# Attention weighting in batches of four probability tiles, with three value tiles made a few steps earlier

## What was changed

A batch no longer falls in the steps with m mod 8 of 3, 4, 6 and 0. In each step with m divisible by four two batches now follow each other, on tiles m - 4 to m - 1. Of the four value tiles of a group, tiles 0, 1 and 2 are made in its own steps 13, 14 and 15 and tile 3 in step 2 of the next group; the wait that guards their bank moves from step 15 to step 13.

```diff
@@ -506,14 +506,15 @@
 
                         if 1 <= G and G + 1 < NG and i < 2:
                             key_stats(G + 1, range(2 * i, 2 * i + 2))
-                        if i == GT - 1 and G < NG:
+                        if i == GT - 3 and G < NG:
                             if G + 2 < NG:
                                 pe.wait_ge(ph["k_ready"], G + 3)
                             else:
                                 out_read(outputs(G)[1])
-                            value(G, 0)
-                        if i < TT - 1 and 1 <= G <= NG:
-                            value(G - 1, i + 1)
+                        if i >= GT - 3 and G < NG:
+                            value(G, i - (GT - 3))
+                        if i == 2 and 1 <= G <= NG:
+                            value(G - 1, TT - 1)
                         if i == TT and 1 <= G <= NG:
                             pe.wait_ge(ph["v_ready"], G)
                             pe.wait_ge(ph["shift"], G)
@@ -597,10 +598,8 @@
                         if n + 2 < NS:
                             score(n + 2)
                         if m >= 2:
-                            late = m % PAIR
-                            if late == 3 and m < NS:
-                                weigh(m - 3)
-                            elif late in (0, 4, 6):
+                            if m % 4 == 0:
+                                weigh(m - 4)
                                 weigh(m - 2)
                         projections(G, i)
                         if n < NS:
```

## The program it belongs to

```python
q, k, v = (proj(Wq, bq), proj(Wk, bk), proj(Wv, bv))
scores = jnp.einsum('bhqd,bhkd->bhqk', q, k) / math.sqrt(hd)
truth_penalty = jax.nn.sigmoid(truth_gate) * (jnp.linalg.norm(k, axis=-1, keepdims=True) * 0.01)
logp = jax.nn.log_softmax(scores, axis=-1)
entropy = -jnp.sum(jnp.exp(logp) * logp, axis=-1, keepdims=True)
...
mean_score = scores.mean(axis=-1, keepdims=True)
...
smoothness = -jnp.abs(scores[..., 1:] - scores[..., :-1]).mean(axis=-1, keepdims=True)
...
scores = scores - truth_penalty + balance_adjustment + order_bonus + justice_adjustment + harmony_smooth
attn = jax.nn.softmax(scores, axis=-1)
out = jnp.einsum('bhqk,bhkd->bhqd', attn, v)
out = out.transpose(0, 2, 1, 3).reshape(B, S, D)
return out @ Wo.T + bo
```

## Baseline

| | before |
|---|---|
| time, median of 3 | 1574.76 us (1570.96 to 1575.75) |
| profiled execution, its own time | 1575.31 us |
| its span | 1573.2 us |
| TensorE (PE) busy | 1472.1 us, 94% |
| VectorE (DVE) busy | 1055.5 us, 67% |
| ScalarE (ACT) busy | 782.1 us, 50% |
| GpSimd (POOL) busy | 481.6 us, 31% |
| mean granted TensorE clock | 0.973 |

### One profiled run, no edit

The page is one execution under the profiler, slowest core; times in us unless marked ns, Lnnn a source line. Parts: engine busy times, 40 slices in busy tenths (PEclk is TensorE's granted clock), DMA queues, the critical chain, the costliest instruction groups (busy, mean ns, idle before and its releaser), DMA issues. The chain is left out here.

```text
span 1573.2 us, 20487 instructions
## 1 busy us (share of the span) xinstructions
PE 1472.1 (94%) x6816; PEld 1019.0 (65%) x6816; DVE 1055.5 (67%) x2012; ACT 782.1 (50%) x1679; POOL 481.6 (31%) x522
## 2 busy tenths in 40 slices
PE   5799999999999999889999997899999969999998
PEld 3455545555555555268888885677777748888886
DVE  6778888888888887235454546678787854545444
ACT  2668887888877878412122124555555521221210
POOL 0566667666663321100110104323232320101010
PEclk9789999999999999999999998999999989999999
DMA  8877776676666440070000002000000014000000
GB/s 264 114 136 115 116 127 102 108 135 109 109 109 112 62 61 1 27 306 23 1 1 0 1 1 67 14 1 1 1 1 1 1 46 201 28 1 27 1 27 27
DMA packets 64407, 101.70 MB, mean 65 GB/s; under 512 B 5524, under 2 KB 26780, under 8 KB 64304
## 3 DMA queue, kind: packets, MB, share of 16 engines
q1 hardware_dynamic: 64304, 100.40, 31.0%
HBM read 48.59 MB, written 13.63 MB: 40 GB/s over the span
## 5 line engine op out<-in xcount | busy, mean ns | idle before, releaser
L1140 PE MATMUL bank<-ffn_nH,ffn_wf 128*128 128x512 f32 x768 | 301.4, 392 | 13.4 <-DMA ffn_wf<-ffn_q 13.4
L1140 PE MATMUL bank<-ffn_nL,ffn_wf 128*128 128x512 f32 x768 | 300.7, 392 | 0.0
L1199 ACT ACTIVATE ffn_h<-bank,col 128x512 f32<-128x512 f32 x96 | 66.2, 690 | 408.7 <-PE bank L1140 408.7
L1230 DVE SCALAR_TENSOR_TENSOR ffn_h<-bank,col,ffn_h 128x512 f32<-128x512 f32 x96 | 72.0, 750 | 272.6 <-PE bank L1140 272.6
L715 ACT ACTIVATE att_PT<-bank,coef 128x512 f32<-128x512 f32 x256 | 174.7, 684 | 68.2 <-PE bank L476 67.1
L1087 POOL TENSOR_TENSOR X<-X,ffn_N 128x512 f32<-128x512 f32 x28 | 35.4, 1293 | 558.7 <-DVE ffn_N L1220 558.7
L910 DVE SCALAR_TENSOR_TENSOR att_E<-bank,att_nmax,att_E 128x512 f32<-128x512 f32 x256 | 189.5, 740 | 4.5 <-ACT att_E L673 4.0
L673 ACT ACTIVATE att_E<-bank,att_nmax 128x512 f32<-128x512 f32 x256 | 175.3, 685 | 7.4 <-DVE att_nmax L798 7.2
L460 PE MATMUL bank<-att_Ds,att_Qs 96*128 96x512 f32 x256 | 170.9, 668 | 7.0 <-DVE att_Ab L905 3.4
L798 DVE TENSOR_REDUCE att_nmax<-bank 128x1 f32<-128x512 f32 x256 | 174.1, 681 | 2.2 <-PE bank L448 1.5
L1140 PEld LDWEIGHTS bank<-ffn_nH,ffn_wf 128*128 128x128 f32 x768 | 145.5, 190 | 44.4 <-DMA ffn_wf<-ffn_q 14.0
(11 more groups left out here) (165 smaller groups left out, 2893.8 us busy)
## 6 DMA issues: line engine op xcount, KB each, us to landing
ffn_wf<-ffn_q SPq DMA_DIRECT2D x24, 768.0 KB, 11.9
att_Ks<-att_tmp SPq DMA_DIRECT2D x48, 256.0 KB, 5.8
att_Qs<-att_tmp SPq DMA_DIRECT2D x48, 256.0 KB, 10.2
att_Ds<-att_tmp SPq DMA_DIRECT2D x48, 256.0 KB, 5.8
ffn_q<-wreg SPq DMA_DIRECT2D x36, 256.0 KB, 10.7
X<-x SPq DMA_DIRECT2D x8, 1024.0 KB, 5.5
out<-X SPq DMA_DIRECT2D x16, 256.0 KB, 2.0
wreg<-w_gate SPq DMA_DIRECT2D x12, 256.0 KB, 3.0
```

Of the source, the lines that this page charges most:

```text
L1140: mm = pe.matmul(bank[2 * j + i % 2][:, :], w[:, k, :], part[:, k, :], start=(k == 0 and part is ph["nH"]), stop=(k == KT - 1 and part is ...
```

## Forecast, written ahead of the run

TensorE was taken to bound attention. Saving 13 to 19 us, against 10 to 14 us of waits and 1 us at the stage's end, was stated as net about -5 us: 1570 us, range 1559 to 1583.

## Measured

Run time went up by 0.68%.

| | before | after |
|---|---|---|
| time, median | 1574.87 us (1570.96 to 1578.22) | 1586.32 us (1582.93 to 1587.66) |
| ratio | | 1.0068, 95% interval 1.0055 to 1.0082 |
| span of the profiled execution | 1573.2 us | 1584.2 us |
| mean granted TensorE clock | 0.973 | 0.964 |

A forecast was written before the change was run, and what follows sets the result against it.

The forecast's parts named there:

- The waits: Fourth step's score product after a pair, waiting for VectorE's third product with E: 48 x 0.2 to 0.3 = 10 to 14 us.
- the last pair at the stage's end: At the stage's end the last two batches stand whole, where there was one batch: 1 us added.
- TensorE bounds attention: In attention TensorE sets the pace: from 300 to 400 us busy 99.55 of 100 us, VectorE 85.14.
- A pair saves 0.2 to 0.3 us: Going into and out of 32-wide products, paid by 64 pairs instead of 128 batches: 13 to 19 us of TensorE less.
- VectorE's small work: In VectorE's chain after a pair: 0.5 to 0.7 us beside seven operations 0.6 us apart, ending at about 5.8 us.
- All steps taken as alike: In attention, each of the three steps without a batch after a pair takes about 1.6 us.
- The value tiles are the same work in other steps: In attention, moving the value tiles leaves their work the same; no time was put on it.
- Its strongest case for a slower kernel: Where VectorE's extra work meets ScalarE's chain, 48 waits of 0.5 us: 24 against 15 saved, about 1584 us; slower 0.26.

## Review

### Why the prediction was wrong

**Main cause.** The pairs of batches save about 18 us of TensorE's own time, and the three steps without a batch behind each pair (the thin steps) cost more than that: TensorE now waits there for VectorE's sums of differences, and its clock falls. The waits: with the pairs alone, and three useless score products added in each of ten thin early steps, the clock fell nowhere from 115 to 620 us in the trace, and attention took 562.4 us, against 558.0 before. So some 22 us, waits all but for the last pair at the stage's end, ate the 18, where 11 to 15 us were forecast. The clock: the whole change has ten stretches at half clock and took 572.5 us in attention; with the same useless products it had three and took 565.0 us, and the ratio of the whole time went from 1.0068 to 1.0027. That the waits are for VectorE's chain with these sums in it is shown by leaving out the second half of their columns: the changed kernel became 20 us faster (ratio to the unedited kernel before 0.9938 instead of 1.0068), the kernel before 3 us (0.9981).

**TensorE bounds attention (right for the kernel before).** It was busy 99.55 of 100 us and a cut of 0.3 us in 116 operations of VectorE changed its time by 0.2%. It holds less in the groups before the first output products, where a step with nothing but its score, difference and transposed score products took 1.60 us, as much as a step with a projection. The step that failed was to keep this while moving TensorE's work: a mean share of 85% for VectorE says nothing of three steps in a row without a batch.

**A pair saves 0.2 to 0.3 us (right).** By the distances between the transposed score products, one in each step, a batch costs 1.20 us and a pair without a wait 2.12 us, so a pair saves 0.28 us and 64 pairs 18 us; 13 to 19 were forecast. The Trainium skill, "TensorEngine Tiling (Array Packing)", section "Key Properties", says that changing the tiling mode drains TensorE; the trace agrees in that the 0.28 us go with one change of mode in and out, though it doesn't show the drain itself.

**The waits (the term that was mis-sized, and laid at the wrong instruction).** The prediction put 0.2 to 0.3 us of waits behind three of a group's four pairs, 10 to 14 us in all, at the score product of the next pair's step. Three of four was right. But the wait comes one step earlier and is larger: the difference product of the third thin step needs VectorE's sum from the step before, since all difference tiles share one bank. TensorE's step took 2.22 us there instead of 1.55 before steps 8 and 12, and 2.04 before step 4, and another 0.1 us was lost in the pair's step, the one place that the prediction had. Together that is some 2.1 us in a group, against 0.5 us of waits in the kernel before and 4 x 0.28 = 1.1 us saved. A later group at the full clock grew from 36.95 to 37.3 us. VectorE's small work was also taken as too little: between the sum behind a pair and the third product with E it was 0.85 us (L935 and L806, 0.20 and 0.65 us from their starts to the next) and not 0.5 to 0.7, and this product ended 6.2 us after the pair's difference product began (316.02 to 322.19), not 5.8. Two of VectorE's sums lie in that chain, which is why halving them frees it. Where VectorE's operation for the weights' powers (L806) drops out, from group 12 on, the third thin step ahead of step 8 takes 1.62 us in the changed kernel itself.

**All steps taken as alike (wrong).** The prediction counted about 1.6 us for any step without a batch. In the groups before the first output products the steps 4 to 6 have no projections at all, and the batches of the steps with m mod 8 of 3, 4 and 6 were what filled them. With the pairs such a group takes 36.0 or 36.1 us at the full clock instead of 34.8, with the useless products or without. That is 1.2 us in each of four or five groups, and with the sums cut to half it is gone (34.8 us). These groups also had five of the ten falls of the clock: the groups 2 to 5 account for 10.7 of the 14.5 us by which attention grew.

**"The value tiles are the same work in other steps" (wrong).** Moved alone they made the kernel 0.8% slower (1.0082), more than the whole change. Without them in steps 0 and 1 the steps 1 to 3 of a later group took 0.6 us more than their work at the full clock, with TensorE held by ScalarE's chain (normalisation and probabilities), as that trace reads; and the clock fell four times. Beside the pairs the move costs less: the pairs alone have a ratio of 1.0038, the whole change 1.0068, with 37.2 and 37.3 us for a later group; what differs is three stretches at half clock against ten.

**The clock (not in the sum at all).** The kernel before ran at the full level from 115 to 620 us (2.4 GHz); the changed one fell to 1.2 GHz ten times for 3.4 us. A later group with such a stretch took 38.3 us and the one behind it 37.1, against 37.3 without; an early group 37.2 against 36.1. So one costs 0.8 to 1.1 us, and ten about 10 us; with seven of them gone attention was 7.5 us shorter in the trace and the kernel some 6 us faster. Ahead of four of the falls TensorE had waits of 0.3 to 1.0 us in step after step; ahead of the other six it ran small products of four columns in steps 0 and 1 and was busy by the profile's count. It was never idle for long. The Trainium skill, "TensorE: Matmul & The Clock Gate", section "A second HAM failure mode: psum-queue depth-cycling", tells of a kernel whose frequent short idles between groups of matmuls made the clock go to and fro; this trace agrees for the four, with waits of 0.33, 0.41 and 0.96 us ahead of one fall. The Trainium skill, "TensorE: Matmul & The Clock Gate", section "Terms", puts the penalty of half clock at half of the time spent in it. By that a stretch of 3.4 us would cost 1.7 us, an estimate; the groups here show 0.8 to 1.1 us, since TensorE would have waited for part of it anyway: step 7 took 1.95 to 1.99 us behind a fall instead of 2.2.

**The sum and the other side.** The middles of the prediction's own terms, 16 us saved, 12 of waits and 1 at the end, give -3 us and not the stated -5; this slip of 2 us changes nothing. Its strongest case for a slower kernel, waits of 0.5 us at 48 places where VectorE's extra work comes, 24 us against 15 saved and 1584 us, is near what happened (1586 us, with some 22 us of waits against 18 saved) and has the mechanism in part; the clock is missing from it, and that the total came so near is partly luck.

**What stays open.** The shares overlap, as waits bring on the falls: the runs show about 6 us for seven falls and about 17 us more for the sums in the changed kernel than in the one before, and these must not be added. A version with no falls and full sums was run for the pairs alone only (ratio 1.0024), not for the whole change. The counts of falls are those of one execution of each kernel. That ScalarE's chain is what held TensorE when the value tiles were moved alone was read from the trace and not tested.

### What to carry to other kernels

Work of the bottleneck engine that is bunched to save switches also stops filling the steps that it leaves. Before moving it, follow the other engines through the thin steps and ask every instruction of the bottleneck, in order, which answer it needs; the one with a single buffer comes first. The 18 us taken off TensorE were worth nothing while most third thin steps ended on a VectorE chain up to 0.7 us longer than the step. Shorten that chain first: with half of each sum left out in both, the changed kernel beats the kernel before by 0.4%.

### What the runs showed of the hardware

Added matmuls made a kernel faster: 30 score products of 0.23 us each, put into waits, brought it from a ratio of 1.0068 to 1.0027, with three stretches at half clock in the trace instead of ten. And the clock fell right behind a stretch where TensorE is busy by the profile's count: the first of these windows ends as the fall begins and reads 3.20 of 3.20 us busy at the full clock, and the second, with the fall in it, 5.00 of 5.00 us busy with a granted clock of 0.66.

```profile
268.00:271.20 3.20, 3.20 (x28) 2.65 (x21) 2.28 (x7) 2.90 (x6) 2.50 (x9) 1.00 1.09 124
270.00:275.00 5.00, 5.00 (x25) 4.48 (x24) 4.33 (x11) 3.45 (x9) 4.27 (x9) 0.66 0.91 123
```

Both are the changed kernel's. Its small products of four columns run in steps 0 and 1 of group 6, from 268.40 to 270.9 us, with other products between them.
